# A transformer layer on one core: one wait of each second expert product for VectorE's sums instead of two, and the wait of first products for the transposed rows at one expert only

## The edit

In the first product, the wait for `xnT_ready` is made at expert 0 only; in the second product, the wait for `y_added` is made once, before the first half, with the value that the second half had (adds up to 2e - 2 done), in place of one wait per half (adds up to m - 3 done).

```diff
     def first_product(pe, n, u, e):
-        pe.wait_ge(xnT_ready, done(n))
-
+        if e == 0:
+            pe.wait_ge(xnT_ready, done(n))
         pe.wait_ge(hid32_ready, n * E + e - 1 + LEAD * E)
...
         def second_product(n, e):
             pe.wait_ge(hid_ready, n * E + e + 1)
+            pe.wait_ge(y_added, n * YB + e * TT // 2 - 1 + LEAD * YB)
             for t in range(TT):
                 m = e * TT // 2 + t // 2
-                if t % 2 == 0:
-                    pe.wait_ge(y_added, n * YB + m - 2 + LEAD * YB)
                 for i, (a, z) in enumerate(PRODUCTS):
```

## What the kernel has to compute

```
x = x + attn(layernorm(x), Wq, Wk, Wv, Wo, bo)
h = layernorm(x)
gates = softmax over the two highest of (cosine scores + h @ w_route)     # per token, 8 experts
hid = gelu(einsum("bsd,edh->bseh", h, w1) + b1)
out = x + sum over e of gates[e] * (hid[e] @ w2[e] + b2[e])
```

## The kernel as it stood

| | before |
|---|---|
| time, median of 3 runs | 1643.83 us (1642.79 to 1644.79) |
| the profiled execution: own time, span | 1644.18 us, 1642.4 us |
| granted TensorE clock, mean | 0.994 |
| TensorE busy | 1585.9 us, 97% of the span |
| ScalarE busy | 1309.0 us, 80% |
| VectorE busy | 760.9 us, 46% |
| second products (line 1773), TensorE | 1536 matmuls, 209.5 us |
| first products (line 1740), TensorE | 768 matmuls, 201.5 us |
| VectorE's adds of lines 1936 (with the accumulator) | 448, 191.7 us |

### Its profile

One profiled execution on the slowest core, in us unless ns is written; L12 is line 12 of the kernel. 1 busy time (PEld: TensorE's weight loads), 2 busy tenths in 40 slices (PEclk: granted clock), 3 DMA queues, 4 the chain that ended last, 5 costly groups with the idle time before them and its releaser, 6 DMA issues. The chain is left out here.

```text
span 1642.4 us, 32034 instructions
## 1 busy us (share of the span) xinstructions
PE 1585.9 (97%) x11815; PEld 856.4 (52%) x11815; DVE 760.9 (46%) x1788; ACT 1309.0 (80%) x1543; POOL 799.1 (49%) x644
## 2 busy tenths in 40 slices
PE   6899999999999999999999999999999999999998
PEld 5543433343333333333433333333588888888887
DVE  7532432334233333333211313133388787887887
ACT  6589999899898999989899999998755555465563
POOL 4653545446445464444542432435455655555552
PEclk9899999999999999999999999999999999999999
DMA  6996574746647366572847726610111212112100
GB/s 234 295 198 169 116 126 130 138 98 113 131 139 136 88 122 124 144 112 91 135 101 165 110 37 136 90 33 8 58 40 46 69 38 75 40 38 77 38 24 31
DMA packets 82749, 167.97 MB, mean 102 GB/s; under 512 B 10588, under 2 KB 39428, under 8 KB 74948
## 3 DMA queue, kind: packets, MB, share of 16 engines
q1 hardware_dynamic: 82628, 166.35, 45.1%
HBM read 99.20 MB, written 67.11 MB: 101 GB/s over the span
## 5 line engine op out<-in xcount | busy, mean ns | idle before, releaser
L921 ACT ACTIVATE b_probs<-bank 128x1024 f32<-128x1024 f32 x1088 | 1009.2, 1116 | 87.5 <-PE bank L744 85.0
L1001 POOL TENSOR_TENSOR b_probs<-b_probs,b_tri 128x512 f32<-128x512 f32 (+1 forms) x320 | 340.6, 1079 | 560.3 <-ACT b_probs L921 560.2
L764 PE MATMUL bank<-b_probs,b_v 128*32 128x512 f32 (+3 forms) x5120 | 582.8, 541 | 14.3 <-POOL b_probs L1001 10.5
L744 PE MATMUL bank<-b_q,b_k 48*128 48x512 f32 (+3 forms) x2560 | 434.7, 420 | 11.0 <-DMA b_v<-v_dram 6.9
L744 PEld LDWEIGHTS bank<-b_q,b_k 48*128 48x128 f32 x2560 | 204.4, 185 | 401.6 <-ACT b_probs L921 246.4
L1894 POOL TENSOR_TENSOR c_hid<-c_hid,c_hid 128x512 fp32r<-128x512 f32 x128 | 165.4, 1293 | 184.0 <-ACT c_hid L1858 183.4
L1855 ACT ACTIVATE c_hid<-bank,c_b 128x512 f32<-128x512 f32 x128 | 88.3, 690 | 187.8 <-PE bank L1740 184.9
L1936 DVE SCALAR_TENSOR_TENSOR c_acc<-bank,c_gates,c_acc 128x256 f32<-128x256 f32 x448 | 191.7, 474 | 68.4 <-PE bank L1773 68.0
L764 PEld LDWEIGHTS bank<-b_probs,b_v 128*32 128x32 f32 x5120 | 110.7, 108 | 203.7 <-issue 149.6
L1251 DVE STREAM_TRANSPOSE b_o<-bank 128x512 f32<-128x512 f32 x64 | 45.9, 717 | 353.5 <-PE bank L764 353.5
L1773 PE MATMUL bank<-c_w,c_hid 128*128 128x256 f32 x1536 | 209.5, 285 | 0.1
(11 more groups left out here) (140 smaller groups left out, 1153.1 us busy)
## 6 DMA issues: line engine op xcount, KB each, us to landing
parts_dram<-a_parts SPq DMA_DIRECT2D x64, 512.0 KB, 7.9
b_q<-parts_dram SPq DMA_DIRECT2D x90, 256.0 KB, 8.6
b_k<-parts_dram SPq DMA_DIRECT2D x90, 256.0 KB, 18.8
v_dram<-a_v SPq DMA_DIRECT2D x16, 1024.0 KB, 5.0
b_v<-v_dram SPq DMA_DIRECT2D x15, 1024.0 KB, 24.8
a_x<-x SPq DMA_DIRECT2D x16, 512.0 KB, 3.9
att_dram<-b_on SPq DMA_DIRECT2D x256, 32.0 KB, 1.7
c_att_sb<-att_dram SPq DMA_DIRECT2D x16, 512.0 KB, 4.5
```

The source lines that it names most:

```text
L744: mm = pe.matmul(scores_slot(m)[:, side, part.columns], k_sb[g % 2][of, pair, part.keys], q_sb[g % 2][of, pair, part.tokens], start=True, ...
L764: mm = pe.matmul(bank[2 * HD * j:2 * HD * (j + 1), 6 + half[chunk], part.queries], v_heads[g % 2][:, part.kb, j, :], probs[(2 * n + j // 2 ...
L921: nc.scalar.activation(probs[m % PB][:], scores_slot(m), ACT.Exp, scale=1.0 / HD).then_inc(probs_ready, 1)
L1001: nc.gpsimd.tensor_tensor(of, of, tri_sb[:].unsqueeze(2).to_broadcast([P, 2, len(steps[n].masked), P]), ALU.mult).then_inc(probs_masked, 1)
```

## Forecast, written ahead of the run

TensorE was taken to set the expert stage's time, with VectorE's adds running without a gap in the last chunk; 1643.8 + 3.5 (chunk borders) + 2.8 (last chunk) = 1650.1 us, 8 in 10 between 1645.5 and 1655.

## On the chip

The kernel needs nearly the same time, 0.39% more.

| | before | after |
|---|---|---|
| time, median of 6 runs | 1643.62 us (1642.6 to 1644.79) | 1650.28 us (1649.64 to 1651.7) |
| ratio, 95% interval | | 1.0039 (1.0029 to 1.0049) |
| the profiled execution: own time, span | 1644.18, 1642.4 us | 1649.64, 1647.8 us |
| granted TensorE clock, mean | 0.994 | 0.994 |
| TensorE busy | 1585.9 us | 1582.3 us |

The account below looks back on a forecast made before the run.

Parts of the forecast that it names:

- The waits that are taken away: TensorE's expert stage: 16 waits fewer per chunk, given no price because starts stay 1.40 us apart.
- The way named for a result that is not slower: TensorE's queue: each of some 240 removed waits costs a hidden 0.03 us, giving 7 us back, 1643 us; within 0.2% 0.19.
- The stalls at the chunk borders: Last and first expert of some 14.5 chunks: existing waits absorb most, 0.24 us lost per chunk, 3.5 us.
- the release: From the end of a VectorE add to the start of the waiting TensorE product: 0.12 us, an estimate.
- The last chunk becomes a ring of two engines: Last chunk, no first products between: VectorE idles 0.4 us for each of seven experts, 2.8 us.
- its 0.2 us for that start: Last chunk: VectorE needs about 0.2 us to start its adds, part of the 1.2 us delay.
- The sum: Whole kernel: 3.5 us at chunk borders and 2.8 us in the last chunk on 1643.8, giving 1650.1 us.
- One term: The chunk-border loss at last and first experts: 0.24 us over some 14.5 chunks, 3.5 us.
- the other too small: The last-chunk loss: 0.4 us idle for each of seven experts, 2.8 us.
- the shift of VectorE's work could add more: Later chunks: stalls shift VectorE's work, and its later lag could add a few more us.
- the share of the last expert in the border loss: Last expert of a chunk: the group after the second product goes at 1444.17 instead of 1444.08, 0.09 us lost.
- that of the first: First expert of a chunk: the first product behind it goes at 1449.44 instead of 1449.29, 0.15 us lost.

## Looking back

### Why the prediction was right

The main cause: merging the two waits of a second product into one, with the later of the two values, makes TensorE wait before the first half for adds that it did not need, where VectorE is behind. With the single wait in the last chunk alone the kernel took 1.0020 of its time before (3.3 us), with it in all other chunks 1.0023 (3.8 us), with both 1.0039 (6.7 us). The expert stage alone, from its first products in a row to VectorE's last sum, scatters less than the whole: in one profile each it grew by 3.02, 2.75 and 5.82 us. TensorE's stalls stand in the traces just where the wait asks for more, with VectorE's adds as their releaser. Used only for experts 1 to 6 of all chunks but the last, where the adds are done in time, it cost nothing that can be measured: 1.0002 (0.9993 to 1.0011).

Point by point:

- **The waits that are taken away have no measurable price.** Forecast so because first and second products start 1.40 us apart with their waits in place. With 202 waits fewer per execution and no new stall the stage was 0.04 us shorter, within its scatter, and with the first products' waits alone taken away the time was 0.9999 (0.9989 to 1.0008). The way named for a result that is not slower, 0.03 us for each of 240 waits, would have shown as some 6 us. The Trainium skill, page "Advanced Engine Details and Errata", section "Network/Comms", gives 50 to 100 ns for a sequencer that reads a semaphore's value; it does not say that a wait costs this. If each wait did, in series, 202 of them would be 10 to 20 us by an estimate from the page's figure; this case shows none of it on the path. What went with the 202 waits is 97 instructions of TensorE's queue, 13 of 51 ns and 84 of 32 ns in the trace, 3.35 us in all. The stage is not shorter by them, so they were hidden behind the matmuls ahead; the other waits had no instruction of their own.
- **The stalls at the chunk borders are mostly absorbed.** The prediction let the product start later and then took off what TensorE had waited behind it before. The stalls are there (0.51 us at the last expert, 0.74 us at the first), but TensorE had to wait behind each anyway, 0.40 us for the norm and 0.33 us for the transposed rows, both for work of VectorE that the stall does not delay. It had also waited in the middle of the same product, for the second half: expert 0's product took 1.79 us and one that waits for nothing 1.58. All of these waits are gone. At the first expert the product starts 0.81 us later behind the bias product than before, and by the start of the next group 0.60 us of that is back; at the last expert 0.67 and 0.54 us. With the single wait in all chunks but the last, the stalls are 18.1 us in the table of waits, and 2.75 us are lost. The forecast was 0.24 us per chunk and 3.5 us; measured 0.18 to 0.19 us and 2.75. The term was too large by a quarter, and its two errors in part cancel, which is luck: the release took 0.06 us from the add's end and not 0.12, but a product after an idle stretch needs 1.52 us until the next group starts and not 1.40, and the groups behind regain some of that, since they no longer start from idle themselves (from the transposes to the next group it is 0.80 us, 0.84 before; from the first product behind expert 0 to the next group 1.39 us, 1.49 before).
- **The last chunk becomes a ring of two engines.** Without first products in between, TensorE and VectorE share a stage whose pace was VectorE's adds, 1.58 us per expert. The single wait lets half a product start only after the first pair of adds of the expert before, with one pair left to cover it: 0.14 us release, 0.98 us until VectorE starts on the half, 0.89 us of adds, 2.01 us per expert. Forecast 0.4 us for each of seven experts, 2.8 us; measured 0.43 us and, with the single wait in the last chunk alone, 3.02 us. The size came out in part by luck. The forecast put 1.06 us on half a product with its tail and VectorE's start, and its 0.2 us for that start had no row behind it; the trace shows 0.98 us for all three. With the release that made 1.2 us of delay against one pair of adds of 0.79, 0.4 us idle; the trace shows 1.12 us and 0.35 us idle. But four adds that begin after idle time take 1.66 us and not 1.58, which the forecast left out, and 0.35 + 0.08 is 0.43.
- **The sum.** 6.3 us forecast; the stage shows 5.8 and the time 6.7. Both lie in the interval of the time, 4.8 to 8.1 us, and ahead of the stage only one first product lost a wait. One term was too large by 0.7 us and the other too small by 0.2, so the sum is off by only 0.5 us of the stage. That the median of the time, 1650.28 us, came within 0.2 us of the 1650.1 us forecast is luck as well: the time scatters by more than that.
- **The stalls do not grow.** That the shift of VectorE's work could add more did not happen: the chunk is 30.04 us on the mean and does not lengthen from first to last, and the parts add up. The single wait at expert 7 alone cost 1.11 us of the stage, at expert 0 alone 1.55, at all experts of these chunks 2.75; and 3.02 + 2.75 us of last chunk and others stand against 5.82.

What was read wrong is small: the share of the last expert in the border loss (0.09 us forecast, 0.08 measured) was right, that of the first was taken as 0.15 and is 0.10. Of the removed waits, the prediction named 16 per chunk; there are 15, eight in second and seven in first products, and its 240 for the whole is right.

### What to carry to other kernels

A wait that is already met cost nothing measurable on a busy TensorE here, so merging waits for their own sake has nothing to win; with the later value it moves a need forward, and that is paid where the releasing engine is behind. Cost a new stall by the waits behind it: find the next places where the engine idles anyway, in the middle of a product too, and whether their releasers are delayed by the stall; only what is left over is lost. Look at the first and last rounds of a pipeline by themselves: the one chunk without filler work between products cost more than the 15 with it (3.02 and 2.75 us). There a ring of buffers (three banks here) is in effect one shorter if the wait asks for one more of them to be free than the next piece of work uses.

### What the runs showed of the hardware

A wait in the middle of a merged group is not listed as idle time: expert 0's product took 1.79 us in the kernel before, and 1.68 once the wait stood ahead of it, while 1.58 is the length of a product that waits for nothing. Idle time in the table of waits thus grew by more (10.1 us) than the stage did (5.8).

A product that starts after idle time is itself longer: 1.52 us to the next group's start, not 1.40 to 1.42. Its first weight load is not ahead of it. The timeline of the weight loads, after:

```profile
1443.79 1.48 PEld L1772 LDWEIGHTS bank<-c_w,c_hid 128*128 128x128 f32 x12 [0.95 <-DVE c_acc L1935]
```

starts with the matmuls at 1443.79, where before it ran 0.23 us ahead of them, at 1441.79 for 1442.02:

```profile
1441.79 1.68 PEld L1773 LDWEIGHTS bank<-c_w,c_hid 128*128 128x128 f32 x12
```

By the Trainium skill, page "TensorE: Matmul & The Clock Gate", section "Step-by-step: what each phase is for", TensorE pulls weight loads ahead of matmuls that are in flight; these rows agree, and after a stall there is nothing in flight to hide the load behind. That this load (0.19 us long) is what the extra 0.1 us consists of was not tested.
